# Edge softmax laid out on 128 partitions of 392 edges, its second scans replaced by masked corrections, with the read-out in the same stage

### What is the reference?

```python
alpha = jnp.einsum('ehc,ehc->eh', q[dst], kj) * scale      # attend: scores, E x 4
amax = jax.ops.segment_max(alpha, dst, num_segments=n)     # softmax stage
expa = jnp.exp(alpha - amax[dst])
asum = jax.ops.segment_sum(expa, dst, num_segments=n)
alpha = expa / (asum[dst] + 1e-16)
msg = (v[src] + e) * alpha[..., None]                      # aggregate
out = jax.ops.segment_sum(msg, dst, num_segments=n)
...
kv = jnp.einsum('blhd,blhe->bhde', k, v)                   # attend sums M, the read-out stage makes kv @ wo
k_sum = jnp.sum(k, axis=1)
```

### What does the change do?

- The score table becomes one row of 4 heads for each edge, padded to 50176 = 128 x 392 edges. Attend stores the scores as DVE leaves them; the turn on PE and the copy on ACT go.
- Softmax holds 392 edges on each of 128 partitions. Setup loads the destinations in that layout, with one neighbour on either side.
- The second local scan of each head becomes one operation: with a mask that is open up to the first segment border of the partition, the start is added and the maximum is taken (for the sum: start times mask, added). The masks and the smallest gate of each partition are computed once, ahead of the scores.
- Shift, exponential, addition of 1e-16, reciprocal, product and split go head by head, with copies on ACT.
- The operations of the read-out stand between those of the softmax, in one block; the stage and its barrier go.
- The weight table becomes 13 rows of 50176; the store writes 13 x 392 bf16 from each partition, aggregate loads 13 x 512 by columns, and each semaphore wait of SP in aggregate's sweep carries an increment.

```diff
 (attend)
-        sc = [t.sb(f"at_sc{s}", [P, P // T, T]) for s in range(2)]
-        scT = [t.sb(f"at_scT{s}", [H * T, P]) for s in range(2)]
+        sc = [t.sb(f"at_sc{s}", [P, T, H]) for s in range(2)]
...
-                        late.wait(sp, scT_copied)
-                        rows = H * T
-                        to = (K.score_tab[late.j * rows:(late.j + 1) * rows, :] if late.static else
-                              K.score_tab[bass.ds(late.j * rows, rows), :])
-                        sp.dma_start(to, scT[late.s][:]).then_inc(sc_out[late.s], 16)
+                        late.wait(sp, sc_done)
+                        if late.last():
+                            late.back(1).wait_dma(sp, sc_out)
+                        sp.dma_start(edge_tiles(K.score_tab, late), sc[late.s][:]).then_inc(sc_out[late.s], 16)
...
-                        nc.tensor.transpose(psS, sc[score.s][:].rearrange("p h t -> p (h t)"),
-                                            K.ident[:]).then_inc(scT_done, 1)
...
-                        nc.scalar.copy(scT[score.s][:], psS[0:H * T, :]).then_inc(scT_copied, 1)
 (softmax)
-        score = t.sb("sm_score", [NU, H, U])
+        score = t.sb("sm_score", [P, H, FE])
...
-                    for h in range(H):
-                        ins = nc.vector.tensor_tensor_scan(to[:, h, along], gate[:, along], frm[:, h, along],
-                                                           start[:, h:h + 1], op0, op1)
+                def hand_over(n, to):
+                    end = FE - 1 if scans[n][0] == "on" else 0
+                    nc.vector.tensor_copy(hand[:], to[:, :, end]).then_inc(hand_ready, 1)
+
+                def take_over(n):
+                    way, op0, op1, empty, g = scans[n]
+                    along = along_of(n)
+                    nc.vector.memset(carry[:], empty)
+                    dve.wait_ge(turned, n + 1)
+                    chained(nc.vector.tensor_copy(chain[:], psX[0:H, 0:P]))
+                    nc.vector.tensor_tensor_scan(carry[:, 1:P + 1][:, along], gates[:, g, along], chain[:, along],
+                                                 empty, op0, op1).then_inc(carry_ready, 1)
+                    dve.wait_ge(turned_back, n + 1)
+                    chained(nc.vector.tensor_copy(start[:], psZ[:, 0:H]))
+
+                def fix_head(n, h, to):
+                    way, op0, op1, empty, _ = scans[n]
+                    first = (kept_on if op0 == ALU.mult else open_on if way == "on" else open_back)
+                    return nc.vector.scalar_tensor_tensor(out=to[:, h, :], in0=first[:], scalar=start[:, h:h + 1],
+                                                          in1=to[:, h, :], op0=op0, op1=op1)
...
+                nc.vector.tensor_tensor_scan(open_on[:], pen[:, 0:FE], floor[:], 0.0, ALU.add, ALU.max)
...
+                for h in range(H):
+                    ins = scan_head(1, h, fwd, whole)
+                chained(ins)
+                hand_over(1, whole)
+                dve.wait_ge(ro_vec, 1)
+                for d in range(DC):
+                    ins = nc.vector.tensor_tensor(kvm[:, d, :], kvm[:, d, :], K.head_mask[:], ALU.mult)
+                ins.then_inc(kvm_ready, 1)
+                take_over(1)
+                for h in range(H):
+                    ins = fix_head(1, h, whole)
+                    if h:
+                        nc.vector.tensor_tensor(score[:, h - 1, :], score[:, h - 1, :], whole[:, h - 1, :], ALU.subtract
+                                                ).then_inc(shifted, 1)
+                    chained(ins)
...
-                chained(nc.vector.tensor_scalar(whole[:], whole[:], 1e-16, None, ALU.add))
-                chained(nc.vector.reciprocal(whole[:], whole[:]))
-                chained(nc.vector.tensor_tensor(score[:], prob[:], whole[:], ALU.mult))
+                def part(h):
+                    dve.wait_ge(lifted, h + 1)
+                    chained(nc.vector.reciprocal(whole[:, h, :], whole[:, h, :]))
+                    nc.vector.tensor_tensor(share[:, h, :], prob[:, h, :], whole[:, h, :], ALU.mult).then_inc(shared, 1)
...
-                sp.dma_start(K.wgt_tab.rearrange("(u r) e -> u (r e)", r=WR),
-                             wgt[:].rearrange("u h e -> u (h e)")).then_inc(wgt_out, 16)
+                sp.dma_start(K.wgt_tab.rearrange("w (p f) -> p w f", p=P), wgt[:]).then_inc(wgt_out, 16)
 (aggregate)
-                    frm = (K.wgt_tab[st.j * WR:(st.j + 1) * WR, :] if st.static else
-                           K.wgt_tab[bass.ds(st.j * WR, WR), :])
+                    frm = (K.wgt_tab[:, LAST:LAST + U] if st.last() else
+                           K.wgt_tab[:, st.j * U:(st.j + 1) * U] if st.static else
+                           K.wgt_tab[:, bass.ds(st.j * U, U)])
...
-                sweep(sp, NU, 4, 4, body, cycle=4, reach=2)
+                sweep(sp, NU, 4, 4, body, cycle=4, reach=2, apart=K.sp_waits)
...
-STAGES = [setup, project, attend, softmax, readout, aggregate, combine]
+STAGES = [setup, project, attend, softmax, aggregate, combine]
```

More of the change, by code:

```diff
@@ L55 @@
 WR = 3 * H + 1
+FE = NU * U // P
+EP = P * FE
+FULL = E // FE
+REST = E - FULL * FE
+assert FULL == P - 1
 GW = C + 1
@@ L271, in setup @@
         src_f = t.sb("src_f", [NU, U])
+        same = t.sb("same", [NU, U + 1])
         dst_f = t.sb("dst_f", [NU, U + 2])
@@ L345, in _ @@
                 sp.dma_start(K.run_tab[E:E + 1, :], zero_row[:]).then_inc(fills_out, 16)
-                sp.wait_ge(fills_out, 32)
+                sp.wait_ge(win_filled, 1)
+                for to, frm in window_loads:
+                    sp.dma_start(to, frm, allow_slow_non_contiguous=True).then_inc(win_in, 16)
+                sp.wait_ge(score_filled, 1)
+                sp.dma_start(K.score_tab[E:EP, :].rearrange("e h -> (e h)").rearrange("(p f) -> p f", p=16), no_score[:]).then_inc(fills_out, 16)
+                sp.wait_ge(win_in, 16 * len(window_loads))
+                sp.wait_ge(fills_out, 48)
             @block.gpsimd
@@ L393, in _ @@
                                         channel_multiplier=1).then_inc(const_done, 1)
[L394 to L397, removed]
             @block.vector
@@ L1076, in softmax @@
         t = Tools(nc, ctx)
-        raw = t.sb("sm_raw", [NU, H, U])
-        score = t.sb("sm_score", [NU, H, U])
[L1079 to L1097, removed]
+        raw = t.sb("sm_raw", [P, FE, H])
@@ new lines, in softmax @@
+        score = t.sb("sm_score", [P, H, FE])
+        fwd = t.sb("sm_fwd", [P, H, FE])
+        whole = t.sb("sm_whole", [P, H, FE])
+        prob = t.sb("sm_prob", [P, H, FE])
+        share = t.sb("sm_share", [P, H, FE])
+        left = t.sb("sm_left", [P, H, FE])
+        wgt = t.sb("sm_wgt", [P, WR, FE], BF16)
+        dst_f = t.sb("sm_dst_f", [P, FE + 2])
+        same = t.sb("sm_same", [P, FE + 1])
+        pen = t.sb("sm_pen", [P, FE + 1])
+        floor = t.sb("sm_floor", [P, FE])
+        open_on, open_back, kept_on = [t.sb(f"sm_{n}", [P, FE]) for n in ("open_on", "open_back", "kept_on")]
@@ new lines, in softmax @@
+        tiny = t.sb("sm_tiny", [P, 1])
+        gmin = t.sb("sm_gmin", [P, 3, H])
+        hand = t.sb("sm_hand", [P, H])
+        gates = t.sb("sm_gates", [H, 3, P])
+        chain = t.sb("sm_chain", [H, P])
+        carry = t.sb("sm_carry", [H, P + 2])
+        start = t.sb("sm_start", [P, H])
+        MT = t.sb("ro_MT", [P, DC, D])
+        kvm = t.sb("ro_kvm", [P, DC, P])
+        kvT = t.sb("ro_kvT", [P, DC, P])
+        ks = t.sb("ro_ks", [P, DC, P])
+        psX = t.psum("sm_psX", [P, 512])
@@ new lines, in softmax @@
+        psY = t.psum("sm_psY", [P, 512])
+        psZ = t.psum("sm_psZ", [P, 512])
+        psT = t.psum("ro_psT", [P, DC, D])
+        psV = t.psum("ro_psV", [P, DC, D])
+        psKT = t.psum("ro_psKT", [P, DC, D])
+        psS = t.psum("ro_psS", [P, DC, D])
+        psG = t.psum("ro_psG", [P, DC, D])
+        score_in, wgt_out, tiny_set, vec, gate_vec, gates_turned = t.sems(
+            "sm_score_in", "sm_wgt_out", "sm_tiny_set", "sm_vec", "sm_gate_vec", "sm_gates_turned")
+        score_dve, score_act, hand_ready, turned, carry_ready, turned_back = t.sems(
+            "sm_score_dve", "sm_score_act", "sm_hand_ready", "sm_turned", "sm_carry_ready", "sm_turned_back")
@@ L1099, in softmax @@
+        scans = [("on", ALU.add, ALU.max, -BIG, 0), ("back", ALU.add, ALU.max, -BIG, 1),
+                 ("on", ALU.mult, ALU.add, 0.0, 2), ("back", ALU.add, ALU.max, -BIG, 1)]
         with nc.Block() as block:
@@ L1117, in chained @@
                     dve.wait_ge(vec, count[0])
[L1119 to L1123, removed]
-                    for h in range(H):
-                        ins = nc.vector.tensor_tensor_scan(to[:, h, along], gate[:, along], frm[:, h, along],
[L1126 to L1136, removed]
-                        chained(nc.vector.scalar_tensor_tensor(
-                            out=hand[:, 0, :], in0=hand[:, 0, :], scalar=K.last_unit[0:NU, 1:2],
```

(169 more changed lines are left out.)

163 lines of the change are left out of this document (64 added, 99 removed).

### What does the profiler show before the change?

One profiled execution on the slowest core, in us unless ns is written; L12 is line 12 of the kernel. 1 busy time (PEld: TensorE's weight loads), 2 busy tenths in 40 slices (PEclk: granted clock), 3 DMA queues, 4 the chain that ended last, 5 costly groups with the idle time before them and its releaser, 6 DMA issues. The chain is left out here.

```text
span 3419.1 us, 83094 instructions
## 1 busy us (share of the span) xinstructions
PE 2996.6 (88%) x19961; PEld 2717.1 (79%) x19961; DVE 2937.0 (86%) x8489; ACT 1985.3 (58%) x4227; POOL 2405.9 (70%) x2884
## 2 busy tenths in 40 slices
PE   2888888799999999999247689999999999999998
PEld 1666666688888898898235489999999898999998
DVE  4888888788888888888779889999999899999998
ACT  1666666233333333233037677888878787878786
POOL 2888888677777777777124377777777777777775
PEclk8999999999999999999669999999999999999999
DMA  3666666666666666666148733333334343444442
GB/s 119 232 239 242 237 240 232 203 194 193 189 191 193 194 192 193 190 191 177 34 131 272 244 115 106 113 108 111 112 112 113 107 114 105 113 109 112 111 112 77
DMA packets 318197, 544.54 MB, mean 159 GB/s; under 512 B 72786, under 2 KB 141898, under 8 KB 317710
## 3 DMA queue, kind: packets, MB, share of 16 engines
q1 hardware_dynamic: 261442, 435.12, 38.6%
q0 software_dynamic: 56448, 104.73, 13.6%
q10 hardware_dynamic: 144, 3.20, 0.2%
HBM read 329.93 MB, written 214.24 MB: 159 GB/s over the span
## 5 line engine op out<-in xcount | busy, mean ns | idle before, releaser
L1504 POOL DMA_INDIRECT cb_ax<-run_tab,cb_last_edge x392 | 386.7, 987 | 137.8 <-issue 116.6
L849 POOL DMA_INDIRECT at_kv<-kv_tab,at_idx x392 | 397.3, 1014 | 120.2 <-issue 119.2
L855 POOL DMA_INDIRECT at_qd<-q_tab,at_idx x392 | 373.6, 953 | 119.5 <-issue 111.0
L1056 ACT ACTIVATE at_ex<-at_z,minus_one 128x512 f32<-128x512 f32 x196 | 141.8, 724 | 422.6 <-DVE at_z L896 422.6
L1018 PE MATMUL at_acc<-at_xn,at_phi 128*128 128x257 f32 x1568 | 373.5, 381 | 0.0
L226 POOL DMA_INDIRECT pos_tab<-pj_number,pj_pos x294 | 300.0, 1020 | 81.1 <-issue 50.6
L1768 ACT ACTIVATE cb_xm<-cb_x,cb_mb,cb_rs 128x256 f32<-128x256 f32 x392 | 214.5, 594 | 217.2 <-POOL cb_mb L1523 217.2
L180 PE MATMUL at_psK<-mixks_high,at_xnT_low 128*128 128x386 f32 x784 | 299.9, 382 | 33.2 <-DVE at_z L896 33.2
L1018 PEld LDWEIGHTS at_acc<-at_xn,at_phi 128*128 128x128 f32 x1568 | 289.6, 190 | 33.1
L1519 POOL TENSOR_TENSOR cb_rs<-cb_ve,neg_half 128x2 f32<-128x2 f32 x196 | 144.3, 736 | 176.0 <-DVE cb_nm L1604 173.4
L182 PE MATMUL at_psK<-mixks_high,at_xnT_high 128*128 128x386 f32 x784 | 267.7, 341 | 0.0
(11 more groups left out here) (294 smaller groups left out, 11010.0 us busy)
## 6 DMA issues: line engine op xcount, KB each, us to landing
pj_x<-in_x_dram SPq DMA_DIRECT2D x98, 512.0 KB
kv_tab<-pj_pr SPq DMA_DIRECT2D x98, 512.0 KB
at_x<-in_x_dram SPq DMA_DIRECT2D x98, 512.0 KB
cb_x<-in_x_dram SPq DMA_DIRECT2D x196, 256.0 KB, 2.8
out_dram<-cb_y SPq DMA_DIRECT2D x196, 256.0 KB
skip_tab<-at_skip SPq DMA_DIRECT2D x98, 258.0 KB
cb_ax<-skip_tab SPq DMA_DIRECT2D x196, 129.0 KB, 3.1
q_tab<-pj_pr SPq DMA_DIRECT2D x98, 256.0 KB
```

The costliest lines, as they stand in the source:

```text
L849: nc.gpsimd.indirect_dma_start(out=kv[st.slot(6)][:, n, :], out_offset=None, in_=K.kv_tab[:, :], in_offset=bass.IndirectOffsetOnAxis(ap=id ...
L855: nc.gpsimd.indirect_dma_start(out=qd[st.slot(6)][:, n, :], out_offset=None, in_=K.q_tab[:, :], in_offset=bass.IndirectOffsetOnAxis(ap=idx ...
L1504: nc.gpsimd.indirect_dma_start(out=ax[st.slot(8)][:, n, 0:C], out_offset=None, in_=K.run_tab[:, :], in_offset=bass.IndirectOffsetOnAxis(ap ...
```

### What were the times without the change?

| what | us |
|---|---|
| median time | 3422.37 |
| profiled execution: its own time, its span | 3420.85, 3419.1 |
| attend: first row of softmax after it | 1647.72 |
| softmax: load issued, scores there | 1647.72, 1652.41 |
| softmax: first scan begins, last ends | 1654.45, 1711.16 |
| softmax: weights stored from | 1735.27 |
| readout: first row, last row's end | 1742.01, 1751.81 |
| aggregate: first rows | 1752.45 |

### What was expected?

DVE's one chain through softmax and read-out (105 us) was taken to set the time where the change acts; -25 - 7.6 - 10.5 + 1.5 + 0.3 + 2 = -39 us gave 3383 us, range 3373 to 3394.

### Faster or slower?

Faster: a run takes 1.2% less time than it did.

The changed kernel takes 3381.35 us (median of 4 runs, 3379.42 to 3386.76), the kernel before 3422.41 us beside it (4 runs, 3422.02 to 3425.63): ratio 0.9881, 95% interval 0.9863 to 0.9898, 41 us less. The profiled execution took 3379.42 us with a span of 3377.7 us.

A forecast was written before the change was run, and what follows sets the result against it.

The forecast's parts named there:

- hand-over: In softmax, the scan over the ends of all partitions between local scan and next operation; some 1.9 us each pass.
- The scans: Softmax, first scan to last correction: four passes of 7.4 us, plus 2 for shift and exponential; 25 us less than 56.7.
- the correction: Masked operation replacing a second scan in softmax: about 0.5 us each for 392 elements, 2.0 for four.
- read-out work, a term of its own: The read-out's DVE operations put between the softmax scans: 1.5 us back.
- The tail: Softmax after the scans, up to the weight store: 24.1 us becomes 16.5, 7.6 less, with the reciprocal at 9.9.
- The read-out: Stage between softmax and aggregate: its 10.5 us go, its DVE work between the scans costs 1.5 back.
- Before the first scan: Start of softmax: masks outlast the score load by about 1.3 us, shorter first copies give back 1; +0.3 us.
- The weight store: End of softmax: 1664 pieces of 784 bytes in place of 98 long ones; 2 us more than 6.7.
- Attend: Stage ahead of softmax: no gain expected, as POOL's eight gathers make each unit's 10.3 us without waiting for another engine.
- The feared ways to a slower kernel: Small score stores delay attend's gathers or SP lags in aggregate: 0.5 us per unit, 49 us, 3432 us; slower 3%.

The follow-up runs named there:

- whole tiles on DVE: Changed kernel with shift, exponential, addition, reciprocal, product and split on whole tiles of 1568 elements again, additions and casts on DVE, none of the tail on ACT; 3348.74 us.
- seven kernels: The changed kernel, its four versions with parts undone (singly or all three), and its two with 8 or 60 memsets more; 3287.79 to 3381.35 us.
- the nine kernels: The kernel before, the changed one, four with parts undone, and three with memsets added (8 to each, 60 to the changed); 3287.79 to 3422.41 us.

### Why was the prediction right?

Forecast 3383 us, range 3373 to 3394; measured 3381.35.

**The main cause.** Between attend and aggregate DVE works through one chain, and the change shortens the way from the score load to aggregate's first work from 104.8 to 64.7 us. Undoing parts on the chip splits these 40.1 us: 22.5 us are what remains when masks, head-by-head work and the fold of the read-out are all undone, that is the layout (392 edges in a row in place of 512 on 98 partitions, the smallest gates computed once in place of four times, no second transpose in a hand-over); the other 17.6 us are those three parts together. Alone, putting the second scans back costs 4.7 us, the read-out's own stage 9.7, whole tiles on DVE 4.1. The largest single part is row length, some 14 us: each group of four scans takes 1.0 us less (4.57 to 3.57, or 4.81 to 3.81 with a start), eight groups in all, the reciprocal 3.0 less (12.95 to 9.95), the other rows of the tail and shift and exponential the rest. The shorter hand-overs give another 7.0 us, four of 3.6 to 3.8 us that take 1.95.

**The scans.** Forecast: 25 us less from the first scan to the end of the last correction, by scaling each row with its length. Measured: 23.5 less, of which read-out work, a term of its own, takes back only 0.2. Most of the miss is the correction, priced by an operation of another stage with the same form: four came out at 2.24 us for a forecast 2.0, 1.0 us over four passes. Four local scans took 3.57 us for a forecast 3.5, another 0.3.

**The tail.** Forecast 7.6 us less, measured 7.2, with the read-out's last subtraction (0.68 us) standing in it. In the kernel with the read-out in its own stage the tail took 16.5 us, which is what was forecast. Right, since the reciprocal stays on DVE at about 10 us.

**The read-out.** Forecast: 10.5 us go with the stage, 1.5 come back. Measured: 10.5 go and 0.9 come back. Most of the operations sit in the gaps of the hand-overs, where DVE waited for PE's transposes; the last subtraction stands in the tail, where DVE otherwise waits for a cast of ACT.

**Before the first scan.** Forecast +0.3 us, measured +1.2. The mis-sized term is the masks: I let them outlast the score load by 1.3 us; ACT had the scores at 1650.83, DVE took them at 1653.40, 2.6 us later. With the second scans put back, and so no masks, the first scan began 1.8 us sooner.

**The weight store.** Forecast +2 us, with no row behind it, for 1664 pieces of 784 bytes; measured -0.1 (6.74 to 6.63 us from the issue to the next stage). This step was wrong: the pieces cost nothing that can be seen.

**How close the sum came.** Forecast -39 us for these stretches, measured -40.1. That is partly luck: with the read-out's work counted apart, the scans and the work before them came out 1.3 and 0.6 us worse than forecast, the store 2.1 us and the read-out's work 0.6 us better.

**Attend.** Forecast: no gain from the transposes and copies taken away, since POOL's gathers follow each other without a wait for another engine. The gather group stayed at 1017 ns and 305 ns of issue (1010 and 305 in the kernel before), and the stage ended 1.2 us earlier, less than its scatter: seven kernels with the same code up to there issue the score load between 1639.6 and 1652.8 us. So nothing in attend can be claimed to the microsecond. The feared ways to a slower kernel, small score pieces and SP's increments in aggregate, did not show: aggregate and combine took 1666.5 us against 1666.6.

**What the forecast did not know.** It took the last stage as given, and the last stage came out equal. That holds for this pair, but by luck: in both kernels DVE stands still for about 4 us in each of 22 passes through the last loop (91.9 and 88.6 us in all). Eight one-column memsets ahead of it took the stall away: 3335.38 us for the kernel before, 3287.79 for the changed one. The change happens to leave the loop at the same place of DVE's compiled program, 1213. At 1217, where the kernel with the read-out in its own stage has it, there was no stall; had the change moved the loop there, its measured gain would by estimate have been 130 us (41 and the 89 of the stall), with the same work done. With the stall gone from both, the stretch from softmax to aggregate still differs by 40.2 us, so the change's own worth is 40 us either way.

What the traces show of the stall: it comes with 110 more packets on the instruction queue (144 against 34), five in each pass, and in each of the 22 standstills two of them start, so instructions are loaded again in each pass. The Trainium skill, page "Runtime: NRT & Kernel Launch", section "Instruction fetch mechanics", says that an engine refills its instruction memory in blocks of 16 KiB (256 instructions), keeps two of them, and stalls at a taken branch whose target is in neither. The trace agrees that a loop can stall on instruction loading at its jump back (4 us, once in each pass). It does not agree on the size of a block: the packets in the loop have 8192 bytes, 128 instructions, and come one by one, and there the measurement decides.

The loop has 292 instructions in the compiled program, 65 of them waits for a semaphore. With a border at 1216 and one every 128 places, it lies across four pieces in the five kernels that stall (it begins at 1201, 1202, 1209, 1213 and 1213) and across three in the four that don't (1217, 1221, 1221 and 1273). The border is read from the trace: at a start of 1213 DVE stands still again before the fourth instruction, at 1209 before the eighth. The places alone would fit pieces of 256 instructions as well; the packets speak for 128. This picture was fitted to the nine kernels after they ran. No run tested it, and other engines' instructions, which the packets do not tell apart, were not looked at.

### What carries over to other kernels?

For a chain on one engine, scale the measured rows by their length and add the hand-overs: that gave the stretch of the scans to within 1.6 us of 33 and the tail to within 0.4 of 17. Before crediting a change (or an experiment) with a whole-kernel difference, cut both traces at the stages it doesn't touch: adding or removing a few instructions ahead of a loop can switch a stall of that loop on or off, and here that was worth twice the change. A wait for "issue" that recurs once in each pass, together with a large packet count on the instruction queue (144 against 34 here), is the sign; a few harmless instructions ahead of the loop are the test. Whoever counts places counts the compiled program, waits for semaphores included.

### What did the runs show of the hardware that I had not expected?

- A loop of 292 DVE instructions lost 4.2 and 4.0 us a pass (91.9 and 88.6 us in 22 passes) when it began at place 1213 of DVE's compiled program, and nothing at 1217, 1221 and 1273. At 1201, 1202 and 1209 the waits for "issue" sum to 46.5, 49.4 and 58.9 us over the stage, with 143 or 144 instruction packets each: the same number of packets, but only one of them starts in each standstill at the jump.
- Instruction packets inside that loop have 8192 bytes (128 instructions), five for each pass where it stalls and none where it doesn't.
- Storing 1.3 MB in 1664 pieces of 784 bytes was as fast as in 98 pieces of 13 KB: 6.6 and 6.7 us from the issue to the next stage's first row.
- The end of the stages paced by gathers scattered by 13 us between single executions of seven kernels with the same code up to there.
